# Expert outputs gathered from PSUM after the first of three chunks of graph rows instead of after the third

## The chip, the cores and the metric

One core of a Trainium2 chip runs the whole network in one launch. Its engines are named as in the profile: PE (TensorE, with PEld for its weight loads), DVE (VectorE), ACT (ScalarE), POOL (GpSimd) and SP (SyncE, which only issues DMAs here). The metric is the device time of one execution in microseconds (us).

## What is computed

A small vision tower: Haar tokens, an attention, 8 experts, a recurrent attention, and at last a graph attention that gates 4 experts. Only the last stage is touched. Its core in the reference, with M = 4096 tokens here:

```python
h = (x_flat @ W_gat).reshape(M, HEADS, NUM_EXPERTS)
e = leaky_relu(a_src[src] + a_dst[dst], 0.2)
ee = jnp.exp(e - segment_max(e, dst)[dst])
denom = segment_sum(ee, dst)
agg = segment_sum(h[src] * (ee / denom[dst])[:, :, None], dst) + b_gat
scores = layernorm(agg).reshape(M, HEADS, 4).mean(1)
topk_s, topk_i = top_k(scores, 2);  w = softmax(topk_s)
for ei in range(4):
    g = where(topk_i == ei, w, 0).sum(-1)
    out = out + g[..., None] * (gelu(x @ W1[ei] + b1[ei]) @ W2[ei] + b2[ei])
h = layernorm(h + out)
```

The gates need every edge of the graph. The experts' outputs need only the tokens: they can be worked out at any time before the gates are applied.

## The kernel before

No scheduler orders this part. Each engine has its list of instructions as the code writes it, and engines wait for each other by semaphores (`wait_ge`, `then_inc`). The stage is `graph_and_experts`; these pieces run beside each other.

**The graph.** Each of the 128 partitions holds a sorted list of `PART` = 192 edges, cut into `NCH` = 3 chunks of `CW` = 64. POOL fetches a row of 24 numbers for every edge from `node_table` by indirect DMAs (L2042), 128 rows each, 156 of them in this execution. `rows_of_chunk` on DVE (L2261) waits for the rows of its chunk (L2269), works out maxima and exponents, hands the exponents to ACT (`dif_s`; `weights`, L2106, one Exp), takes them back (`w_s`, L2288), and sums along the list with 20 scans (L2294, L2297). It then waits until all its own scans are counted, and signals `rows_s` (L2300), upon which SP writes the chunk to the DRAM tensor `segment_table` (L2016). When all three chunks are written (L2050), POOL fetches the last row of each token's segment from there, again with indirect DMAs (L2053, 32 of them; `ends_in[0]` counts the first 16, `ends_in[1]` the others).

**The experts.** PE's `layer1(n)` (L2063, n = 0 to 15: four groups g of 1024 tokens by four experts) writes banks 0 to 3, ACT's `hidden(g)` (L2096) applies Gelu to them (L2103) for four experts, and PE's `layer2(g)` (L2073) multiplies by W2 in four steps, numbered 0 to 15 over all groups, each 16 recorded matmuls (L2083) into banks 6 and 7 by turns. DVE takes each step out of PSUM, adding the bias, into `G.xo` (L2420, `state_x` in the trace), 16 instructions. There are only two banks, so PE's step i waits until DVE has emptied step i-2 (`x_s`, L2080), ACT's `hidden(g)` waits for all of `layer2(g-1)` (`l2_mm`, L2102), and DVE's instruction i waits for step i (`l2_mm`, L2419).

**The end.** `merge_half`, `gates_of`, `first_experts` and `last_experts` join the fetched rows with each token's own row, make the gates, and mix the experts' outputs, in two halves of the tokens (`ends_in[0]` opens the first, `ends_in[1]` the second); then a layernorm and the store.

DVE's list before: rows of chunk 0, 1, 2; the 16 instructions that empty PSUM; the first half; the second half. ACT's list: `hidden(0)`, `weights` of chunk 0, 1, 2, `hidden(1)` to `hidden(3)`, then the end. The graph's loop over passes runs once with this input, so only the code behind the loops counts.

In the trace's names `masked_scores` is the Gelu output, `e_w` are W1 or W2, `e_b` a bias, `h_features` the tokens turned around, `gathered` the fetched edge rows and `node_rows` the rows fetched from `segment_table`.

Of the kernel before, what the change touches and what calls it, by code (L numbers as in the profile page):

```python
# [58 lines left out]
CW, NCH = 64, PART // 64  # L59
# [1838 lines left out]
def graph_and_experts(st, G, A):  # L1898
# [79 lines left out]
    def passes_but_last(eng):  # L1978
        return eng.value_load(G.earlier[0:1, 0:1], min_val=0, max_val=MAX_PASSES - 1)

    def half(g):
        return slice(g * H2, (g + 1) * H2)
# [3 lines left out]
    def part_of(e, c):  # L1986
        return G.xo[:, c, e * D:(e + 1) * D]
# [16 lines left out]
    @block.sync  # L2004
    def _(sp):
        sp.wait_ge(G.table_out, 16)
        sp.dma_start(G.far[:, :], A["table"][FAR:FAR + 1, :].to_broadcast([P, ROW])).then_inc(far_in, 16)
        n = passes(sp)
        with sp.Fori(0, n) as k:
            with sp.If(k > 0):  # L2010
                sp.wait_ge(list_free, k)
                load_list(G, A, sp, k, G.raw, list_in)
            for j in range(NCH):
                c = slice(j * CW, (j + 1) * CW)
                sp.wait_ge(rows_s, k * NCH + (j + 1))
                sp.dma_start(A["ends"].rearrange("(p s) f -> p s f", p=P)[:, c, :], R[:, c, :]  # L2016
                             ).then_inc(rows_out, 16)
        for g in range(LG):
            c = slice(g * LC, (g + 1) * LC)
            sp.wait_ge(normed, g + 1)  # L2020
            sp.dma_start(A["out"].rearrange("b t d -> (b t) d").rearrange("(c p) d -> p c d", p=P)[:, c, :],
                         G.tm[:, c, :]).then_inc(out_s, 16)
        sp.wait_ge(out_s, 16 * LG)
# [69 lines left out]
    @block.scalar  # L2093
    def _(act):

        def hidden(g):  # L2096
            for e in range(EXP1):
                n = g * EXP1 + e
                for u in range(2):
                    act.wait_ge(l1_mm, 2 * n + u + 1)  # L2100
                    if g >= 1 and e == 0:
                        act.wait_ge(l2_mm, CPT * g)  # L2102
                    act.activation(HH[:, u, e, :], G.bank[2 * (n % 2) + u][:, :], ACT.Gelu, bias=b1[:, e:e + 1]  # L2103
                                   ).then_inc(gelu_s, 1)

        def weights(k, j):  # L2106
            act.wait_ge(dif_s, k * NCH + (j + 1))
            act.activation(E[:, :, :, :], E[:, :, :, :], ACT.Exp).then_inc(w_s, 1)  # L2108

        def rescale(k, g):  # L2110
            act.wait_ge(nd_s, k * NH + (g + 2))
            act.activation(zz[:, :, half(g), :], zz[:, :, half(g), :], ACT.Exp).then_inc(ne_s, 1)

        def gate(g):
            c = half(g)
            act.wait_ge(sq_a, g + 1)
            act.activation(t16[:, c, :], agg[:, c, :], ACT.Square).then_inc(sq_b, 1)
            act.wait_ge(std_a, g + 1)
            act.activation(s3[:, c], s2[:, c], ACT.Sqrt, bias=G.ln_eps[:, 0:1], scale=1.0 / 16).then_inc(std_b, 1)
            act.wait_ge(ex_a, g + 1)  # L2120
            act.activation(ex[:, c, :], sc[:, c, :], ACT.Exp).then_inc(ex_b, 1)

        def scaled_experts(g, q):

            act.wait_ge(gates_s, g + 1)
            for c in range(g * H2 + q * (H2 // 2), g * H2 + (q + 1) * (H2 // 2)):
                for e in BY_ACT:
                    ins = act.activation(part_of(e, c), part_of(e, c), ACT.Copy, scale=gates[:, c, e:e + 1])  # L2128
            ins.then_inc(scaled_s, 1)

        def squares(g):
            act.wait_ge(mix_s, g + 1)
            act.activation(Y[:, half(g), :], mixed[:, half(g), :], ACT.Square).then_inc(y_s, 1)

        def root(g):
            act.wait_ge(sum_s, g + 1)
            act.activation(ln_std[:, half(g)], ln_sum[:, half(g)], ACT.Sqrt, bias=G.ln_eps[:, 0:1], scale=1.0 / D
                           ).then_inc(lstd_s, 1)

        act.wait_ge(nd_s, 1)  # L2140
        act.activation(zz[:, :, :, :], zz[:, :, :, :], ACT.Exp).then_inc(ne_s, 1)
        last = passes_but_last(act)
        with act.If(last > 0):
            with act.Fori(0, last) as k:
                for j in range(NCH):
                    weights(k, j)
                for g in range(NH):
                    rescale(k, g)
        act.wait_ge(e_in, 80)
        hidden(0)  # L2150
        for j in range(NCH):
            weights(last, j)
        for g in range(1, NG):
            hidden(g)
        rescale(last, 0)
        gate(0)
        scaled_experts(0, 0)
        rescale(last, 1)
        scaled_experts(0, 1)
        gate(1)  # L2160
        squares(0)
        scaled_experts(1, 0)
        scaled_experts(1, 1)
        root(0)
        squares(1)
        root(1)
# [135 lines left out]
    def merge_half(dve, f, k, g):  # L2302
        c = half(g)
        dve.wait_ge(ends_in[g], k * (16 * H2) + 16 * H2)
        f.then(dve.tensor_tensor(N[:, c, :], N[:, c, :], have[:, c].unsqueeze(2).to_broadcast([P, H2, ROW]), ALU.mult))
        f.then(dve.tensor_tensor(N[:, c, 20:24], N[:, c, 20:24],
                                 no[:, c].unsqueeze(2).to_broadcast([P, H2, HEADS]), ALU.add))
        merge(dve, f, c, k * NH + (g + 2))
# [50 lines left out]
    def _(dve):  # L2359
# [5 lines left out]
        last = passes_but_last(dve)  # L2365
        asked = [dve.value_load(G.asked[0:1, j:j + 1], min_val=16, max_val=16 * CW) for j in range(NCH)]
# [28 lines left out]
        with dve.If(last > 0):  # L2395
            with dve.Fori(0, last) as k:
                f = Steps(dve, own, k * PER)
# [15 lines left out]

        f = Steps(dve, own, last * PER)
        nodes_of_list(dve, f)
        for j in range(NCH):
            rows_of_chunk(dve, f, last, j, asked[j])
        for i in range(2 * NT):
            dve.wait_ge(l2_mm, i + 1)  # L2419
            dve.tensor_tensor(G.xo[:, 2 * i:2 * i + 2, :], G.bank[6 + i % 2][:, :].rearrange("p (c f) -> p c f", c=2),  # L2420
                              b2[:, :].unsqueeze(1).to_broadcast([P, 2, EXP1 * D]), ALU.add).then_inc(x_s, 1)
        dve.wait_ge(x_s, 2 * NT)
        merge_half(dve, f, last, 0)
        gates_of(dve, f, 0)
# [128 lines left out]
```

## Time and profile before

| | |
|---|---|
| median of 3 runs | 885.34 us (885.29 to 887.65) |
| the profiled execution | 886.96 us, span 885.1 us |
| DVE busy | 613.6 us (69%) |
| PE busy | 429.7 us (49%) |
| ACT busy | 250.0 us (28%) |
| POOL busy | 194.6 us (22%) |
| last stage, from the first L2233 to the end | 536.9 to 885.1 us |

Busy shares are averages over very different stages. In the last stage no engine is busy throughout, so it is to be read by its waits: what each engine stands at, and which event ends that. All times below are microseconds from the start of the span of that one execution.

### The profile page before, as it was taken

To read this page: it belongs to the slowest core of one execution; us is meant where nothing else is said; L and a number is where in the kernel's file an instruction comes from. 1 tells how busy PE (TensorE), PEld (TensorE's weight loads), DVE (VectorE), ACT (ScalarE), POOL (GpSimd) and SP (SyncE) were. 2 spreads that over 40 slices of the span, in tenths; PEclk is the share of its full clock that TensorE was granted. 3 is DMA by queue.
4 is the path that set the end of the run, shared out by engine and by line. 5 is a ranking of instruction groups with operands and counts; after the bars stand their busy time and mean duration, and the time that the engine had idled before them with its cause. 6 is when DMAs were issued, how large, how long until landed. Compare 5 with 4: busy or idle time off the path is not lost.

```text
span 885.1 us, 10641 instructions
## 1 busy us (share of the span) xinstructions
PE 429.7 (49%) x3533; PEld 333.0 (38%) x3533; DVE 613.6 (69%) x2100; ACT 250.0 (28%) x556; POOL 194.6 (22%) x202
## 2 busy tenths in 40 slices
PE   5994757545573679968778634000000004349200
PEld 5873757524572125545766423000000004247200
DVE  4999999728699899977798787999300524011685
ACT  2599677019002222223001322000000002013254
POOL 0100000000000000001000047777777743720000
PEclk9998797767586679989689856555555555658555
DMA  9100000000000000001000000111011241000002
GB/s 193 33 1 1 2 1 2 8 21 1 3 3 0 1 0 3 1 1 31 1 1 1 1 23 10 10 9 10 9 46 10 10 42 39 10 4 1 1 0 48
DMA packets 26683, 13.14 MB, mean 15 GB/s; under 512 B 21161, under 2 KB 25833, under 8 KB 26353
## 3 DMA queue, kind: packets, MB, share of 16 engines
q1 hardware_dynamic: 17696, 9.04, 4.0%
q0 software_dynamic: 6016, 2.32, 3.7%
q10 hardware_dynamic: 2904, 0.98, 0.7%
q8 instruction: 30, 0.49, 0.2%
q14 instruction: 37, 0.30, 0.1%
HBM read 8.43 MB, written 3.90 MB: 14 GB/s over the span
## 4 chain that ended last, share of the span: by engine, by line
issue 24%; PE 11%; DVE 10%; another core or an unknown queue 4%; ACT 4%; DVEq 0%; ACTq 0%
PE bank L2083 3%; DVE state_x L1775 2%; PE bank L1537 2%; PE bank L2070 1%; ACT state_x L2128 1%; PE bank L1557 1%; DVE state_x L1772 1%; PE bank L1620 1%; PE bank L1609 1%; PE bank L1597 1%; PE bank L1587 1%; ACT masked_scores L2103 1%; DVE segment_rows L2294 1%; DVE xb L2379 1%
## 5 line engine op out<-in xcount | busy, mean ns | idle before, releaser
L2042 POOL DMA_INDIRECT gathered<-node_table,list_src_i x156 | 154.8, 992 | 151.3 <-issue 151.3
L2083 PE MATMUL bank<-e_w,masked_scores 128*128 128x64 f32 x256 | 41.8, 340 | 225.5 <-DVE state_x L2420 207.4
L2083 PEld LDWEIGHTS bank<-e_w,masked_scores 128*128 128x128 f32 x256 | 40.6, 252 | 229.5 <-DVE state_x L2420 207.8
L434 ACT ACTIVATE dst_one_hot<-dst_lo,sign_edges 128x256 bf16<-128x256 bf16 x224 | 90.7, 513 | 15.1 <-PE bank L491 15.1
L491 PE MATMUL bank<-dst_one_hot 128*128 128x128 bf16 x1024 | 72.6, 244 | 38.4 <-DVE dst_one_hot L561 38.4
L491 PEld LDWEIGHTS bank<-dst_one_hot 128*128 128x128 bf16 x1024 | 71.3, 112 | 39.8 <-DVE dst_one_hot L561 39.5
L561 DVE TENSOR_SCALAR dst_one_hot<-dst_hi 128x256 bf16<-128x256 bf16 x512 | 76.1, 378 | 0.3 <-ACT edge_keys_then_tokens L418 0.3
L2420 DVE TENSOR_TENSOR state_x<-bank,e_b 128x512 f32<-128x512 f32 x16 | 10.9, 690 | 75.7 <-remote 39.7
L2108 ACT ACTIVATE edge_weight_and_decay<-edge_weight_and_decay 128x512 f32<-128x512 f32 x3 | 1.9, 629 | 190.5 <-issue 190.5
L2272 DVE TENSOR_TENSOR_SCAN edge_max_so_far<-before_penalty,edge_max_so_far,gathered 128x64 f32<-128x64 f32 x8 | 2.5, 372 | 72.5 <-DMA gathered<-node_table,list_src_i 72.5
L561 DVE TENSOR_SCALAR dst_one_hot<-dst_lo 128x256 bf16<-128x256 bf16 x288 | 42.8, 368 | 0.0
L2259 DVE TENSOR_REDUCE edge_dst<-state_x 128x192 f32<-128x6144 f32 x4 | 41.6, 10411 | 0.1
L1077 ACT ACTIVATE z_then_h<-bank,e_B,e_A 128x512 f32<-128x512 f32 x32 | 23.0, 774 | 63.3 <-PE bank L898 63.3
L2053 POOL DMA_INDIRECT node_rows<-segment_table,segment_end_i x32 | 30.3, 945 | 32.3 <-DMA segment_table<-segment_rows 22.9
L1204 DVE CUSTOM_DVE_ANT_0 rank_prod_then_keyed<-bank,bin_one_hot 128x128 f32<-128x128 f32 x160 | 34.5, 286 | 0.3 <-DVE slot_key L1196 0.3
L2103 ACT ACTIVATE masked_scores<-bank,e_b 128x512 f32<-128x512 f32 x32 | 19.9, 686 | 50.2 <-PE bank L2083 47.0
L876 POOL PARTITION_ALL_REDUCE bin_max_all<-bin_max x1 | 2.0, 1961 | 140.7 <-DVE bin_max L1218 140.7
L2070 PE MATMUL bank<-h_features,e_w 64*128 64x512 f32 x64 | 26.6, 912 | 12.2 <-ACT masked_scores L2103 11.3
L923 PE MATMUL bank<-h_and_v_then_places,rank_prod_then_keyed 128*128 128x192 bf16 x320 | 30.1, 256 | 2.1 <-DVE rank_prod_then_keyed L1264 1.9
L923 PEld LDWEIGHTS bank<-h_and_v_then_places,rank_prod_then_keyed 128*128 128x128 bf16 x320 | 27.9, 102 | 8.5 <-DVE rank_prod_then_keyed L1264 7.3
L456 POOL PARTITION_ALL_REDUCE left_max<-left_keys x1 | 0.4, 352 | 137.1 <-DVE left_keys L582 137.1
L1272 DVE SCALAR_TENSOR_TENSOR res_and_probs_t_then_h2w<-bank,e_low,h_and_v_then_places 128x512 f32<-128x512 f32 x32 | 22.5, 745 | 5.5 <-PE bank L910 5.0
(448 smaller groups left out, 1042.3 us busy)
## 6 DMA issues: line engine op xcount, KB each, us to landing
gathered<-node_table,list_src_i POOLq DMA_INDIRECT x156
segment_table<-segment_rows SPq DMA_DIRECT2D x3, 768.0 KB
dst_one_hot<-in_L_ffn_edge_index SPq DMA_DIRECT2D x2, 1024.0 KB, 6.8
out_dram<-edge_keys_then_tokens SPq DMA_DIRECT2D x4, 256.0 KB, 2.9
images_then_col_weights<-in_x SPq DMA_DIRECT2D x2, 441.0 KB
images_then_col_weights<-in_x ACTq DMA_DIRECT2D x2, 441.0 KB
e_w<-in_L_ffn_W SPq DMA_DIRECT2D x6, 128.0 KB, 3.8
node_rows<-segment_table,segment_end_i POOLq DMA_INDIRECT x32
```

The source lines that it names most:

```text
L434: ins = act.activation(hot[q % 2][:, :, 64 + HOTS + k, :], x, ACT.Sign, bias=edge[:, k:k + 1])
L491: ins = pe.matmul(G.bank[0][:, 0:P], hot[u][:, b, 0:64, i:i + PAIR], hot[u][:, b, 64:P, i:i + PAIR], start=False, stop=True, skip_group_ch ...
L561: ins = dve.tensor_scalar(hot[q % 2][:, :, at + v, :], x, float(v), None, ALU.is_equal)
L923: ins = pe.matmul(sent[:, k * SENT_RANKS:(k + 1) * SENT_RANKS], keyed[:, q % SEND_BUFS, k, i, :], place[:, q % SEND_BUFS, i, :], start=Fal ...
L1077: act.activation(H1[:, n % 2, u, :], G.bank[2 * (n % 2) + u][:, :], ACT.Relu, bias=w.par["B1"][:, q:q + 1], scale=w.par["A1"][:, q:q + 1]) ...
L1204: o.mark(dve.tensor_tensor_reduce(out=prod[:, t, :], in0=count, in1=hot[:, c, :], scale=1.0, scalar=0.0, op0=ALU.mult, op1=ALU.add, accum_ ...
L2042: pool.indirect_dma_start(Gt[:, j, :], None, A["table"], bass.IndirectOffsetOnAxis(ap=G.src_i[:, j:j + 1], axis=0)).then_inc(gat[g // per_ ...
L2053: pool.indirect_dma_start(N[:, c, :], None, A["ends"], bass.IndirectOffsetOnAxis(ap=end_i[:, c:c + 1], axis=0)).then_inc(ends_in[c // H2], 16)
L2070: pe.matmul(G.bank[2 * (n % 2) + u][:, :], W1[r, e, :], G.hT[r, g * TILE:(g + 1) * TILE], start=True, stop=True).then_inc(l1_mm, 1)
L2083: ins = pe.matmul(G.bank[6 + n % 2][:, (u * EXP1 + e) * D:(u * EXP1 + e + 1) * D], HH[:, u, e, h * P:(h + 1) * P], W2[:, e, :], start=True ...
L2103: act.activation(HH[:, u, e, :], G.bank[2 * (n % 2) + u][:, :], ACT.Gelu, bias=b1[:, e:e + 1]).then_inc(gelu_s, 1)
L2259: f.then(dve.tensor_reduce(AD[:, h, :], by_node.rearrange("p c n -> p n c"), AX_X, ALU.add))
```

## The change

On DVE the 16 instructions that empty PSUM move from behind chunk 2 to behind chunk 0. On ACT `hidden(1)` to `hidden(3)` move from behind `weights` of chunk 2 to ahead of `weights` of chunk 1. Nothing is added but one function table load, and nothing is taken out.

```diff
         hidden(0)
-        for j in range(NCH):
-            weights(last, j)
+        weights(last, 0)
         for g in range(1, NG):
             hidden(g)
+        for j in range(1, NCH):
+            weights(last, j)
         rescale(last, 0)
...
-        for j in range(NCH):
-            rows_of_chunk(dve, f, last, j, asked[j])
+        rows_of_chunk(dve, f, last, 0, asked[0])
         for i in range(2 * NT):
             dve.wait_ge(l2_mm, i + 1)
             dve.tensor_tensor(G.xo[:, 2 * i:2 * i + 2, :], G.bank[6 + i % 2][:, :].rearrange("p (c f) -> p c f", c=2),
                               b2[:, :].unsqueeze(1).to_broadcast([P, 2, EXP1 * D]), ALU.add).then_inc(x_s, 1)
+        for j in range(1, NCH):
+            rows_of_chunk(dve, f, last, j, asked[j])
         dve.wait_ge(x_s, 2 * NT)
```

DVE before, from the last scans of chunk 2 to the first half's merge (L147 is the bookkeeping of its own steps):

```order
L2294 SCALAR_TENSOR_TENSOR segment_rows<-edge_weight_and_decay,segment_rows 128x64 x16
L2297 SCALAR_TENSOR_TENSOR segment_rows<-edge_weight_and_decay,segment_rows 128x64 x4
L147 REGISTER_ALU
L2420 TENSOR_TENSOR state_x<-bank,e_b 128x512 x16
L2304 ISA
L2305 TENSOR_TENSOR node_rows<-node_rows,node_has_edges 128x384
```

DVE after, from the last scans of chunk 0 to the first instructions of chunk 1:

```order
L2295 SCALAR_TENSOR_TENSOR segment_rows<-edge_weight_and_decay,segment_rows 128x64 x16
L2298 SCALAR_TENSOR_TENSOR segment_rows<-edge_weight_and_decay 128x64 x4
L147 REGISTER_ALU
L2420 TENSOR_TENSOR state_x<-bank,e_b 128x512 x16
L2270 REGISTER_ALU
L2273 SCALAR_TENSOR_TENSOR edge_max_so_far<-before_penalty,edge_max_so_far,gathered 128x64 x4
L2275 TENSOR_TENSOR edge_score<-gathered,edge_dst 128x256
```

The 16 instructions now stand between the scans of chunk 0 and the rows of chunk 1.

ACT before, from the first `weights` to the exponents of the first half:

```order
L2108 ACT_TABLE_LOAD
L2108 ACTIVATE edge_weight_and_decay<-edge_weight_and_decay 128x512
L2107 REGISTER_ALU
L2108 ACTIVATE edge_weight_and_decay<-edge_weight_and_decay 128x512
L2107 REGISTER_ALU
L2108 ACTIVATE edge_weight_and_decay<-edge_weight_and_decay 128x512
L2103 ACT_TABLE_LOAD
L2103 ACTIVATE masked_scores<-bank,e_b 128x512 x24
L2111 ISA
L2112 ACT_TABLE_LOAD
L2112 ACTIVATE node_z<-node_z 128x2x64
```

ACT after, the same piece:

```order
L2108 ACT_TABLE_LOAD
L2108 ACTIVATE edge_weight_and_decay<-edge_weight_and_decay 128x512
L2103 ACT_TABLE_LOAD
L2103 ACTIVATE masked_scores<-bank,e_b 128x512 x24
L2107 REGISTER_ALU
L2108 ACT_TABLE_LOAD
L2108 ACTIVATE edge_weight_and_decay<-edge_weight_and_decay 128x512
L2107 REGISTER_ALU
L2108 ACTIVATE edge_weight_and_decay<-edge_weight_and_decay 128x512
L2111 ISA
L2112 ACTIVATE node_z<-node_z 128x2x64
```

The 24 Gelus stand ahead of the second and third Exp. A table load for Exp has come behind them, and the one ahead of L2112 is gone. PE's, POOL's and SP's lists are as they were; what SP and POOL issue is released by `rows_s`, and so moves with the chunks on DVE.

## Rows read from the trace of the kernel before

**Rows 1.** The page: span, and DVE's busy tenths in 40 slices of 22.1 us
```profile
span 885.1 us, 10641 instructions
...
DVE  4999999728699899977798787999300524011685
```
**Rows 2.** The chain that ended last: start us, us, what
```profile
747.68 26.95 another core or an unknown queue
...
775.35 12.66 another core or an unknown queue
```
**Rows 3.** DVE's timeline: start us, us, instruction, [idle before <-what ended it]
```profile
633.28 0.32 DVE L2297 TENSOR_TENSOR_SCAN segment_rows<-edge_weight_and_decay 128x64 f32<-128x64 f32 x1 [1.08 <-issue]
685.54 1.24 DVE L2272 TENSOR_TENSOR_SCAN edge_max_so_far<-before_penalty,edge_max_so_far,gathered 128x64 f32<-128x64 f32 x4 [51.94 <-DMA gathered<-node_table,list_src_i]
...
702.59 0.38 DVE L2297 TENSOR_TENSOR_SCAN segment_rows<-edge_weight_and_decay,segment_rows 128x64 f32<-128x64 f32 x1 [1.01 <-issue]
723.49 1.24 DVE L2272 TENSOR_TENSOR_SCAN edge_max_so_far<-before_penalty,edge_max_so_far,gathered 128x64 f32<-128x64 f32 x4 [20.53 <-DMA gathered<-node_table,list_src_i]
...
736.18 1.78 DVE L2294 TENSOR_TENSOR_SCAN segment_rows<-edge_weight_and_decay,segment_rows 128x64 f32<-128x64 f32 x5 [0.31 <-issue]
...
739.12 1.29 DVE L2420 TENSOR_TENSOR state_x<-bank,e_b 128x512 f32<-128x512 f32 x2
...
746.99 0.69 DVE L2420 TENSOR_TENSOR state_x<-bank,e_b 128x512 f32<-128x512 f32 x1 [2.72 <-issue]
774.66 0.69 DVE L2420 TENSOR_TENSOR state_x<-bank,e_b 128x512 f32<-128x512 f32 x1 [26.98 <-remote]
788.03 1.29 DVE L2420 TENSOR_TENSOR state_x<-bank,e_b 128x512 f32<-128x512 f32 x2 [12.68 <-remote]
...
824.87 0.69 DVE L2420 TENSOR_TENSOR state_x<-bank,e_b 128x512 f32<-128x512 f32 x1 [2.72 <-PE bank L2083]
825.70 0.56 DVE L2305 TENSOR_TENSOR node_rows<-node_rows,node_has_edges 128x384 f32<-128x384 f32 x1
...
844.80 0.56 DVE L2305 TENSOR_TENSOR node_rows<-node_rows,node_has_edges 128x384 f32<-128x384 f32 x1
```
**Rows 4.** PE's timeline
```profile
537.33 3.56 PE L2083 MATMUL bank<-e_w,masked_scores 128*128 128x64 f32 x30
541.63 0.49 PE L2083 MATMUL bank<-e_w,masked_scores 128*128 128x64 f32 x2 [0.74 <-issue]
...
755.26 3.79 PE L2083 MATMUL bank<-e_w,masked_scores 128*128 128x64 f32 x32
775.41 3.67 PE L2083 MATMUL bank<-e_w,masked_scores 128*128 128x64 f32 x16 [16.36 <-issue]
...
799.48 7.36 PE L2083 MATMUL bank<-e_w,masked_scores 128*128 128x64 f32 x64
...
812.69 12.15 PE L2083 MATMUL bank<-e_w,masked_scores 128*128 128x64 f32 x64 [0.98 <-ACT masked_scores L2103]
```
**Rows 5.** ACT's timeline: the start of `hidden(2)`
```profile
792.55 2.42 ACT L2103 ACTIVATE masked_scores<-bank,e_b 128x512 f32<-128x512 f32 x4 [38.40 <-PE bank L2083]
```
**Rows 6.** POOL's timeline: last fetch of edge rows; fetches 1, 16 and 32 of the token rows
```profile
719.25 0.94 POOL L2042 DMA_INDIRECT gathered<-node_table,list_src_i  x1 [0.30 <-issue]
743.07 0.94 POOL L2053 DMA_INDIRECT node_rows<-segment_table,segment_end_i  x1 [22.87 <-DMA segment_table<-segment_rows]
...
761.82 0.95 POOL L2053 DMA_INDIRECT node_rows<-segment_table,segment_end_i  x1 [0.30 <-issue]
...
781.83 0.94 POOL L2053 DMA_INDIRECT node_rows<-segment_table,segment_end_i  x1 [0.30 <-issue]
```
**Rows 7.** SP's timeline: issue of the first chunk's store
```profile
643.16 0.33 SPq L2016 DMA_DIRECT2D segment_table<-segment_rows  x1
```
**Rows 8.** SP's timeline: issue of the second chunk's store
```profile
712.47 0.32 SPq L2016 DMA_DIRECT2D segment_table<-segment_rows  x1
```

## Prediction

> **What bounds the kernel now.** I read the slices of the page first [rows 1]: DVE is the busy engine up to about 640 us, and then all engines have holes. So the last 245 us are to be read by waits, and there the timelines of DVE, PE and POOL lie side by side. DVE stands 51.94 us until the edge rows of chunk 1 have landed, and again 20.53 us for those of chunk 2 [rows 3]: up to 723.5 us POOL's fetches are the bound, and they go on whatever DVE does (the last is issued at 719.25 [rows 6]). Chunk 2 is done at 739.0, and two things start together: SP and POOL (store, then 32 fetches from 743.07 to 782.8 [rows 6]) and the experts (739.12 to 825.56 [rows 3]). The experts are the later: the first half's merge starts at 825.70, right behind their last instruction, when its rows have been there for some 60 us. So the experts' 86.4 us lie on the path, next to 72 us in which DVE stood idle a little earlier. That is what the change exchanges.
>
> A second reading matters as much. Within the experts the chain names 26.95 and 12.66 us as an unknown queue [rows 2]. In PE's timeline steps 4 and 5 are through at 757.3 and 759.05, yet DVE's instructions 4 and 5, which need nothing else, start at 774.66 and 788.03 [rows 3, 4]. PE itself goes on as soon as DVE has answered (775.41). So PE's signals reach DVE 17.4 and 29 us after the matmuls. Such late signals stand nowhere in the trace but beside POOL's indirect fetches or within 14 us behind them: after chunk 0 the last scan ends at 633.6 but SP's store, released by DVE's own count of its scans, is issued at 643.16 [rows 3, 7]; after chunk 1 it is 702.97 and 712.47 [rows 3, 8]; chunk 2's scans are still held up by 0.3 us a piece at 736 although the last fetch was issued at 719 [rows 3, 6]. What makes them late the trace does not show. In the change the experts run from 643 on, with fetches beside them up to 720.
>
> **The change part by part.** Sums are made in the profiled execution's time (886.96 us, span 885.1) and brought to the median of 885.34 by taking 1.6 off.
>
> *The end of the kernel, from the end of chunk 2 (call it T2; 739.0 before).* POOL's first fetch starts 4.0 us behind it, the 32nd ends at T2 + 43.7 (782.77), and an indirect fetch lands 3.3 us after its issue ends (720.19 to 723.49 [rows 3, 6]), so the second half's rows are there at about T2 + 46, with 1 us to either side. From the start of the second merge to the end of the span it is 40.3 us (844.80 to 885.1 [rows 1, 3]), plus 1.8 outside the span. With 1.6 off: T2 + 86.5. Does the first half fit in ahead of it? Its 16 fetches end at T2 + 23.7, land by T2 + 27, and DVE needs 19.1 us for it (825.70 to 844.80 [rows 3]): T2 + 46, just in time. But it is now made beside the fetches: some 40 short instructions that wait for each other's count. Before, they ran with POOL idle. If no count is late this costs nothing; at the rate of chunk 0's late counts (9.5 us for its last scans) up to 10. I take 5: **time = T2 + 91.5**. The new time equals the old one for T2 = 793.8: chunk 2 may end 54.8 us later than before at no loss.
>
> *The experts behind chunk 0.* They start when DVE is through with chunk 0, at 643.1, 96.0 us earlier than before. Without late signals: step 4 ends at 757.3, DVE's 0.7 us, step 6 of 3.67, DVE again, step 7 of 3.67, so `hidden(2)` would start at about 765.4 and not at 792.55 [rows 3, 4, 5], 27.1 us earlier. So the experts need 59.3 us if no signal is late and 86.4 with the delays of before. ACT's 24 Gelus and one load of the Gelu table come with them as they did (the load stands behind the wait for `l2_mm` in both). The load of Exp comes right behind the last Gelu, while DVE is in chunk 1: hidden, and if it were not, 1.3 us. Nothing else waits on ACT's list: `weights(1)` needs chunk 1, which DVE makes after the experts anyway.
>
> With late signals: step by step as before but 96.0 earlier, steps 4 and 5 reach DVE at 678.6 and 692.0. There the likeness ends, since before the fetches were over at 783 and everything flowed from 788 on; now they go on for 28 us more. I let steps 6 and 7 come at the same 13.4 us distance (774.66 to 788.03): 705.4 and 718.8. Then `hidden(2)` starts, and from there to the end of the experts it was 33.1 us (792.55 to 825.6), most of it now behind the last fetch; for what is still late up to 14 us after it I add 5. **Experts end at 757.** The spread: if steps come 4 us faster or slower, 8 us; if PE has the slower of its two paces for steps 8 to 11 (64 matmuls took 7.36 us at 799, and 12.15 at 813 [rows 4]), 5 us more.
>
> *Chunks 1 and 2 behind them.* Their rows have landed by then (723.5), so neither waits for POOL. Chunk 2 took 15.6 us (723.49 to 739.1) with some late counts, and the scans at their own pace would save some 3; chunk 1 with many late ones took 26.9 (685.54 to 712.47). With POOL idle I take 14 each, 28. T2 = 785, and the time is 785 + 91.5 = **876 us**. Both stores on SP's queue come behind their own chunk; the one of chunk 1 no longer has 27 us ahead of the next, but each takes only 4 us, and POOL waits for the last alone.
>
> **Rivals.** *No late signals for PE.* That the same steps 0 and 1 ran beside the fetches at 537.3 to 542.1 with a hole of only 0.74 us in PE [rows 4] speaks for it; that DVE's counts were late in all three chunks speaks against. Experts end at 643.1 + 59.3 = 702.4, chunk 1 as before 26.9 to 729.3, chunk 2 15.6 to 744.9, time 836. The Trainium skill, page "Advanced Engine Details and Errata", section "DMA Bandwidth Details", puts the overhead of a semaphore increment on trn2 at about 1 cycle, and its page "SBUF — State Buffer", section "SBUF: two separate sides", says that only the port pair shared by DVE and GpSimd contends and that PE never waits on anyone. By these rules this rival would come true; the 17.4 us between PE's matmul and DVE's start are against them here.
>
> *Late once.* The same 27.1 us are lost and no more, since the disturbance does not grow with the time spent beside the fetches: experts end at 729.5, chunks at 757.5, time 849. For it: in each place before, the delay in sum was 10 to 30 us. Against it: in the one long case it ended when the fetches did.
>
> *Held until the fetches are over: slower.* If beside the long run of edge fetches PE's signals come at none at all (step 4 waits not 17.4 us but until 14 us behind the last landing, 737.4, as chunk 2's scans suggest), DVE's instruction 4 starts at 737.4 instead of 774.66. What follows step 4 without late signals is 825.6 - 757.3 - 27.1 = 41.2 us, so the experts end at 778.6, T2 = 806.6 and the time is 898. The point from which this decides is T2 = 793.8, experts at 766: one further late step of 9 us beyond my forecast.
>
> *The change does not act.* That would need chunk 0 to end later than 723, or the experts to be hidden already. Neither: chunk 0 waits for no fetch, and DVE's row at 825.70 follows L2420 by 0.1 us. I give it 2%, at 885.
>
> **How the numbers follow.** My forecast, late signals all along the fetches, has 0.42, with 860 to 892 as its own range (steps 4 us apart either way, chunks 12.8 or 15.6, the first half 0 or 10 late); about 0.33 of it is faster than before, 0.07 within 0.3% (about what a measurement of this kernel can tell from no change) and 0.02 beyond. No late signals 0.22, late once 0.20, held until the end 0.14, no effect 0.02. So faster 0.75, the same 0.09, slower 0.16. The range 832 to 893 takes in the first two rivals with a few us for each and leaves out most of the slower one, and the fastest edge: some 0.18. The forecast is 876 us.
>
> **What would show it.** In the new profile: L2420's first instruction on DVE at 643, and its fifth at 679 (17 us after PE's step 4), at 662 for the rival without late signals, at 737 for the slow one. The last L2420 at 757, against 702 or 779. Then chunk 1 without a wait for DMA. POOL's first L2053 fetch at T2 + 4, and DVE's second merge at T2 + 46 to 56 waiting for DMA or for its own counts. The edge fetches themselves must still end near 720; if DVE's moved instructions slow POOL, everything behind 723 moves with them.

## The result, and the profile after

| | median us | lowest to highest | runs |
|---|---|---|---|
| before | 885.57 | 883.60 to 887.65 | 10 |
| after | 901.56 | 895.87 to 905.42 | 10 |

The changed kernel is slower: the ratio is 1.0174, 95% interval 1.0149 to 1.0199. Its profiled execution took 901.75 us with a span of 899.9.

The page of after answers to [rows 1]. In DVE's strip (40 slices of 22.5 us) the hole behind 640 us has not been filled but has grown: from 630 to 765 us six slices in a row have 0 or 1, where before had 3, 0, 0, 5, 2 and 4.

```profile
span 899.9 us, 10641 instructions
...
DVE  4999999637698999967888769997000001370486
...
L2420 DVE TENSOR_TENSOR state_x<-bank,e_b 128x512 f32<-128x512 f32 x16 | 11.0, 691 | 136.2 <-remote 58.1
```

The last line is a costliest group: 16 instructions of 11.0 us in all, with 136.2 us of idle time ahead of them. DVE's timeline shows where these lie; it answers to [rows 3] (start us, us, instruction, idle before and what ended it).

```profile
643.10 1.29 DVE L2420 TENSOR_TENSOR state_x<-bank,e_b 128x512 f32<-128x512 f32 x2 [9.61 <-remote]
664.00 0.69 DVE L2420 TENSOR_TENSOR state_x<-bank,e_b 128x512 f32<-128x512 f32 x1 [19.61 <-remote]
708.79 0.69 DVE L2420 TENSOR_TENSOR state_x<-bank,e_b 128x512 f32<-128x512 f32 x1 [44.10 <-issue]
738.40 0.69 DVE L2420 TENSOR_TENSOR state_x<-bank,e_b 128x512 f32<-128x512 f32 x1 [28.91 <-remote]
...
779.94 0.69 DVE L2420 TENSOR_TENSOR state_x<-bank,e_b 128x512 f32<-128x512 f32 x1 [2.72 <-PE bank L2083]
780.55 1.22 DVE L2273 TENSOR_TENSOR_SCAN edge_max_so_far<-before_penalty,edge_max_so_far,gathered 128x64 f32<-128x64 f32 x4
...
793.31 1.23 DVE L2273 TENSOR_TENSOR_SCAN edge_max_so_far<-before_penalty,edge_max_so_far,gathered 128x64 f32<-128x64 f32 x4 [0.23 <-DVE segment_rows L2298]
...
804.75 1.10 DVE L2298 TENSOR_TENSOR_SCAN segment_rows<-edge_weight_and_decay,segment_rows 128x64 f32<-128x64 f32 x4
831.12 0.56 DVE L2306 TENSOR_TENSOR node_rows<-node_rows,node_has_edges 128x384 f32<-128x384 f32 x1 [25.27 <-DMA node_rows<-segment_table,segment_end_i]
...
859.61 0.56 DVE L2306 TENSOR_TENSOR node_rows<-node_rows,node_has_edges 128x384 f32<-128x384 f32 x1
```

Beside it PE's timeline (as [rows 4]) and ACT's (as [rows 5]):

```profile
644.41 7.09 PE L2083 MATMUL bank<-e_w,masked_scores 128*128 128x64 f32 x32 [103.04 <-DVE state_x L2420]
710.87 4.36 PE L2070 MATMUL bank<-h_features,e_w 64*128 64x512 f32 x8 [59.37 <-issue]
...
732.55 13.91 PE L2083 MATMUL bank<-e_w,masked_scores 128*128 128x64 f32 x64
```
```profile
708.84 1.28 ACT L2103 ACT_TABLE_LOAD   x1 [88.04 <-issue]
710.13 2.42 ACT L2103 ACTIVATE masked_scores<-bank,e_b 128x512 f32<-128x512 f32 x4
...
724.89 0.69 ACT L2103 ACTIVATE masked_scores<-bank,e_b 128x512 f32<-128x512 f32 x1 [4.21 <-remote]
729.80 0.69 ACT L2103 ACTIVATE masked_scores<-bank,e_b 128x512 f32<-128x512 f32 x1 [4.22 <-remote]
746.56 2.42 ACT L2103 ACTIVATE masked_scores<-bank,e_b 128x512 f32<-128x512 f32 x4 [16.07 <-PE bank L2083]
...
751.11 1.27 ACT L2103 ACTIVATE masked_scores<-bank,e_b 128x512 f32<-128x512 f32 x2 [0.44 <-PE bank L2070]
```

PE is through with steps 2 and 3 at 651.5, since 644.41 and 7.09 make 651.50; one step is 3.67 [rows 4], so step 2 ended at about 648.1. DVE gets step 2 at 664.0, 16 us late, and step 3 at 708.79, 57 us late. ACT, which waits for the same count of four steps before `hidden(1)`, starts at 708.84. Two engines that wait for one count set off 0.05 us apart: it is the count that is late, and neither DVE nor ACT. The last edge fetch was issued at 718.87:

```profile
718.87 0.94 POOL L2042 DMA_INDIRECT gathered<-node_table,list_src_i  x1 [0.30 <-issue]
```

The next step, number 4, reaches DVE at 738.40, but its signal was hardly held up: PE only began it at 732.55 and was through with it at about 736.2 (3.67 a step [rows 4]). What kept PE so long is `hidden(1)`. It could not start before the late count at 708.84, and then its eight Gelus took 20.4 us (710.13 to 730.49), since PE and ACT hand banks 0 to 3 to and fro here, and ACT waited 4.2 us for a signal ahead of each of the last three; the eight of `hidden(2)` took 5.8 us (746.56 to 752.38). So signals still came late until 729.80, 11 us after the last fetch.

From 739 on nothing is late, until the token fetches start at 809.95. The function table load behind the Gelus is hidden, as predicted; it takes the place of the one ahead of L2112, so that there is in fact no load more than before. Chunks 1 and 2 take 25.2 us together (780.6 to 805.9); before, with late counts, 26.9 and 15.6.

### The profile page after: what moved, and what is told of

The parts are those of the page before. It is cut to its first block, busy times and chain, and to the rows that moved or that the text cites. A ratio compares the mean times of both kernels' runs of the same rounds, so it can differ in the third digit from the quotient of the medians.

```text
span 899.9 us, 10641 instructions
## 1 busy us (share of the span) xinstructions
PE 437.1 (49%) x3533; PEld 337.3 (37%) x3533; DVE 612.5 (68%) x2100; ACT 249.9 (28%) x556; POOL 194.4 (22%) x202
## 4 chain that ended last, share of the span: by engine, by line
DVE 19%; issue 14%; PE 13%; ACT 3%; another core or an unknown queue 3%; POOL 2%; DMA 1%; DVEq 0%; ACTq 0%; POOLq 0%
PE bank L2083 5%; DVE edge_dst L2260 2%; DVE state_x L1775 2%; PE bank L1537 2%; POOL node_rows L2053 2%; PE bank L2070 1%; DVE state_x L2258 1%; DVE segment_rows L2295 1%; ACT state_x L2128 1%; PE bank L1557 1%; DVE state_x L1772 1%; PE bank L1620 1%; PE bank L1609 1%; ACT masked_scores L2103 1%
## 5 line engine op out<-in xcount | busy, mean ns | idle before, releaser
L2420 DVE TENSOR_TENSOR state_x<-bank,e_b 128x512 f32<-128x512 f32 x16 | 11.0, 691 | 136.2 <-remote 58.1
L2083 PE MATMUL bank<-e_w,masked_scores 128*128 128x64 f32 x256 | 45.4, 364 | 104.2 <-DVE state_x L2420 103.0
L2083 PEld LDWEIGHTS bank<-e_w,masked_scores 128*128 128x128 f32 x256 | 44.6, 276 | 108.3 <-DVE state_x L2420 103.2
L2070 PE MATMUL bank<-h_features,e_w 64*128 64x512 f32 x64 | 32.7, 962 | 78.5 <-issue 62.2
L2070 PEld LDWEIGHTS bank<-h_features,e_w 64*128 64x128 f32 x64 | 14.4, 284 | 93.5 <-issue 68.7
```

The source lines that it names most:

```text
L2070: pe.matmul(G.bank[2 * (n % 2) + u][:, :], W1[r, e, :], G.hT[r, g * TILE:(g + 1) * TILE], start=True, stop=True).then_inc(l1_mm, 1)
L2083: ins = pe.matmul(G.bank[6 + n % 2][:, (u * EXP1 + e) * D:(u * EXP1 + e + 1) * D], HH[:, u, e, h * P:(h + 1) * P], W2[:, e, :], start=True ...
```

## Experiments: what makes the signals late

The theory after the result: POOL's indirect fetches hold up the semaphore counts of the other engines, and the longer they go on without a break the more. The rivals were POOL being busy at all, many small transfers of any kind, and PE being slow for a reason of its own.

**Chunks 1 and 2 without indirect fetches.** The rows of the two chunks come by four plain DMAs of SP, issued early, so they are other rows.

```diff
-            for g in range(fold):
+            for g in range(per_chunk):
...
+        for j in range(1, NCH):
+            for a in range(2):
+                c = slice(j * CW + 32 * a, j * CW + 32 * a + 32)
+                sp.dma_start(Gt[:, c, :], A["table"].rearrange("(p s) f -> p s f", p=P)).then_inc(gat[j], 16)
```

> The changed kernel, but POOL fetches only the 64 columns of chunk 0. The rows of chunks 1 and 2 come by four plain DMAs that SP issues before the loop, so they are other rows than the edges ask for (the data differ, the work does not). From about 602 us to the token fetches POOL has nothing to do. Theory (the edge fetches make PE's signals late): L2420 runs from 643 to about 702 with no idle time of 10 us or more, chunks 1 and 2 end near 728, and the kernel takes about 824 us. Rival (the signals are late because of what PE, ACT and DVE do there, whoever else works): the last L2420 stays near 780 and the time near 900.

Measured: 804.03 us, ratio 0.9061 (0.9034 to 0.9089). DVE's timeline of it:

```profile
626.18 0.86 DVE L2305 TENSOR_TENSOR_SCAN segment_rows<-edge_weight_and_decay 128x64 f32<-128x64 f32 x4
627.19 1.29 DVE L2427 TENSOR_TENSOR state_x<-bank,e_b 128x512 f32<-128x512 f32 x2
631.65 0.69 DVE L2427 TENSOR_TENSOR state_x<-bank,e_b 128x512 f32<-128x512 f32 x1 [3.17 <-PE bank L2087]
635.06 0.69 DVE L2427 TENSOR_TENSOR state_x<-bank,e_b 128x512 f32<-128x512 f32 x1 [2.72 <-PE bank L2087]
...
681.83 0.69 DVE L2427 TENSOR_TENSOR state_x<-bank,e_b 128x512 f32<-128x512 f32 x1 [2.72 <-PE bank L2087]
```

The experts take 55.3 us (627.2 to 682.5) where after took 137.5. No instruction of them waits for "remote". They also start 16 us sooner: chunk 0's last scans stand in one piece and its own count is not late, which the expected 824 had left out, and the experts take 4 us less than the 59 expected.

**The same, with POOL kept busy** by 180 writes of 128x512 numbers into a scratch tile, each waiting for the one before.

```diff
+            for i in range(180):
+                pool.iota(pool_scratch[:, :], [[1, 512]], base=0, channel_multiplier=0).then_inc(scratch_s, 1)
+                pool.wait_ge(scratch_s, i + 1)
             pool.wait_ge(rows_out, 16 * NCH * k + 16 * NCH)
```

> As the kernel with plain DMAs for the rows of chunks 1 and 2, but POOL runs 180 iotas into a scratch tile in place of the fetches left out, so it is busy without issuing a DMA. Theory that the transfers or their descriptors are the cause: PE's signals are on time, last L2420 near 702, about 824 us. Rival that a busy POOL is enough: L2420 has idle times of 20 us and more again and the kernel takes about 900 us.

Measured: 807.21 us, 0.9097 (0.9074 to 0.9121). POOL's group of instructions in 590 to 800 us, then two rows of DVE:

```profile
L2057 POOL IOTA pool_scratch<- 128x512 int32 x180 | 100.5, 558 | 12.2
```
```profile
626.13 1.29 DVE L2432 TENSOR_TENSOR state_x<-bank,e_b 128x512 f32<-128x512 f32 x2
...
679.38 0.69 DVE L2432 TENSOR_TENSOR state_x<-bank,e_b 128x512 f32<-128x512 f32 x1 [2.72 <-PE bank L2092]
```

53.9 us for the experts. A busy POOL, whose every instruction posts a count, does not make signals late.

**The same, with 92 small plain DMAs of SP** (128 x 96 bytes each, from fixed rows) in place of POOL's fetches, issued from the end of chunk 0 on.

```diff
+                if j == 0:
+                    for q in range(CW, 2 * CW + 28):
+                        sp.dma_start(Gt[:, q, :], A["table"].rearrange("(c p) f -> p c f", p=P)[:, q % NC, :]
+                                     ).then_inc(gat[q // CW], 16)
```

> The changed kernel with the 92 fetches of chunks 1 and 2 issued by SP as plain DMAs of the same size (128 rows of 96 bytes each, fixed addresses, other data), from the end of chunk 0 on. If small transfers and their landing counts hold up PE's signals whoever issues them, L2420 has idle times of 20 us or more while they run, and the time is above 850. If it is POOL's own part in an indirect fetch, the signals are on time: last L2420 near 702, time near 824.

Measured: 805.38 us, 0.9077 (0.9039 to 0.9114). SP's timeline and DVE's:

```profile
623.90 45.22 SPq L2020 DMA_DIRECT2D gathered<-node_table  x92
```
```profile
623.59 1.29 DVE L2430 TENSOR_TENSOR state_x<-bank,e_b 128x512 f32<-128x512 f32 x2
...
678.56 0.69 DVE L2430 TENSOR_TENSOR state_x<-bank,e_b 128x512 f32<-128x512 f32 x1 [2.72 <-PE bank L2090]
```

55.7 us. As many transfers of the same size, issued 0.49 us apart and so more than twice as dense as POOL's 1.25, leave the signals alone.

**POOL issues the transfers, but as plain ones** (again fixed rows).

```diff
+                        else:
+                            pool.dma_start(Gt[:, j, :], A["table"].rearrange("(c p) f -> p c f", p=P)[:, j % NC, :]
+                                           ).then_inc(gat[g // per_chunk], 16)
```

> After, but the fetches of chunks 1 and 2 are issued by POOL as 92 plain DMAs of the same 128 x 96 bytes from fixed rows (other data), no list of indices; chunk 0's stay indirect. If it is the indirection that makes signals late, the experts flow: 643.1 to about 698, chunks 1 and 2 behind them, end of chunk 2 at about 725, time about 821. If any transfer that POOL issues does it, as in after: the experts' instruction 4 stands for tens of us behind PE and the time is 890 to 902 (sooner by as much as the plain ones are issued faster than 1.25 us apart).

Measured: 801.90 us, 0.9044 (0.9001 to 0.9087). POOL's timeline and DVE's:

```profile
600.99 48.75 POOL L2047 DMA_DIRECT2D gathered<-node_table  x92
```
```profile
624.74 1.29 DVE L2424 TENSOR_TENSOR state_x<-bank,e_b 128x512 f32<-128x512 f32 x2
629.20 0.69 DVE L2424 TENSOR_TENSOR state_x<-bank,e_b 128x512 f32<-128x512 f32 x1 [3.17 <-PE bank L2087]
...
642.98 0.69 DVE L2424 TENSOR_TENSOR state_x<-bank,e_b 128x512 f32<-128x512 f32 x1 [9.68 <-PE bank L2087]
```

They were issued 0.53 us apart and over at 649.7, so they cover chunk 0's scans and the first eight of the experts' instructions. In after these are the ones that suffered: step 2 was 16 us late and step 3 57, here they are on time. So it is the indirect form that does it. The plain transfers also took fixed rows, in order, where the indirect ones take rows scattered over the table, and they went 0.53 us apart and not 1.25; which part of the indirect form matters, these kernels do not tell. The Trainium skill, page "DMA: Bandwidth & Descriptors", section "SWDGE vs HWDGE vs iDMA", says that direct and indirect DMAs from GpSimd both get their descriptors from software on it. By that alone the two would be alike; for signals of the other engines they are not.

**Pauses between the fetches.** All fetches stay as after has them; POOL only waits now and then until those issued have landed. Three kernels: behind every fourth, eighth and sixteenth fetch of chunks 1 and 2.

```diff
                                                 ).then_inc(gat[g // per_chunk], 16)
+                    if g >= per_chunk:
+                        pool.wait_ge(gat[g // per_chunk], 16 * ASK * (g % per_chunk + 1))
```

(a group `g` is four fetches; the second and third kernel add `g % 2 == 1` and `g % 4 == 3` to the condition)

> After, but in chunks 1 and 2 POOL waits after every fourth indirect fetch until these four have landed (23 groups of about 7.5 us in place of 5, the last landing at about 780 in place of 723). If late signals come from a backlog that grows with fetches in flight, and drain in each gap, the experts run from 643 to about 705 in spite of the fetches, chunk 2 waits for its rows until 780, ends at 794, time about 889. If every fetch holds signals up whatever stands behind it, the experts are held until about 790 and end at 830, time about 950. If lateness goes with the share of time in which POOL fetches (four fifths of before's), something between.

> After, with a wait for landing behind every eighth fetch of chunks 1 and 2 (with every fourth the pauses were 2.3 us each, signals were on time and the experts took 56.6 us). If a pause of 2.3 us in 12 drains what eight fetches held up, the experts run from about 633 to 690 again, the rows of chunk 2 land at about 748 (723 plus 11 pauses), chunk 2 ends at 761, and with 94 us behind it the time is about 856. If four is the most that a pause drains, the experts end some 30 us later but still ahead of the rows or soon behind: end of chunk 2 761 to 785, time up to 880.

> The same behind every sixteenth fetch: a pause of 2.3 us in 22, 5 pauses beside the experts. If the backlog drains at any pause, the rows of chunk 2 land at about 736 and, the experts being over by 700 to 715, chunk 2 ends at 750, time about 845. If lateness grows with the number of fetches between pauses, some of the experts' instructions start 10 us late or more, the experts end at 720 to 760, time 845 to 880. Unlike after in either case: with no pause it is 902.

| pause behind | experts, us | time, us | ratio to before |
|---|---|---|---|
| every 4th | 632.7 to 689.3: 56.7 | 879.87 | 0.9926 (0.9892 to 0.9960) |
| every 8th | 640.2 to 735.2: 95.0 | 851.42 | 0.9604 (0.9560 to 0.9647) |
| every 16th | 640.9 to 778.0: 137.1 | 902.51 | 1.0156 (1.0103 to 1.0209) |
| none (after) | 643.1 to 780.6: 137.5 | 901.56 | 1.0174 (1.0149 to 1.0199) |

The kernel with a pause behind every eighth varied most: 845.71, 851.42, 855.94 and 859.12 us. The time and the ratio in the table are of the first three (with the fourth the median is 853.68, the figure in the next expectation). The timeline is of the fourth, so its 95.0 us for the experts may be some us more than in the others.

One pause in POOL's timeline of the first kernel (fetches 4 and 5 of a row of such), and the third and fourth expert instruction on DVE there:

```profile
635.97 0.94 POOL L2042 DMA_INDIRECT gathered<-node_table,list_src_i  x1 [0.30 <-issue]
639.28 0.94 POOL L2042 DMA_INDIRECT gathered<-node_table,list_src_i  x1 [2.37 <-DMA gathered<-node_table,list_src_i]
```
```profile
637.13 0.69 DVE L2422 TENSOR_TENSOR state_x<-bank,e_b 128x512 f32<-128x512 f32 x1 [3.17 <-issue]
640.55 0.69 DVE L2422 TENSOR_TENSOR state_x<-bank,e_b 128x512 f32<-128x512 f32 x1 [2.72 <-PE bank L2085]
...
716.32 1.24 DVE L2275 TENSOR_TENSOR_SCAN edge_max_so_far<-before_penalty,edge_max_so_far,gathered 128x64 f32<-128x64 f32 x4 [26.98 <-DMA gathered<-node_table,list_src_i]
```

The same two instructions with a pause behind every eighth fetch, and then behind every sixteenth:

```profile
660.40 0.69 DVE L2422 TENSOR_TENSOR state_x<-bank,e_b 128x512 f32<-128x512 f32 x1 [18.89 <-remote]
675.16 0.69 DVE L2422 TENSOR_TENSOR state_x<-bank,e_b 128x512 f32<-128x512 f32 x1 [14.07 <-remote]
```
```profile
662.51 0.69 DVE L2422 TENSOR_TENSOR state_x<-bank,e_b 128x512 f32<-128x512 f32 x1 [20.30 <-remote]
706.61 0.69 DVE L2422 TENSOR_TENSOR state_x<-bank,e_b 128x512 f32<-128x512 f32 x1 [43.41 <-remote]
```

The same fetches, the same order of the experts, only pauses of some 2.3 us added: with one behind four fetches all the experts' signals are on time, with one behind sixteen it is as if there were none. I had expected sixteen to help (845 to 880); it did not at all, so a pause does not simply clear what has piled up. With four, the rows become the bound instead: DVE waits 27 us for chunk 1 and 45 for chunk 2 (889 us had been expected for this case, 879.87 measured). Eight is between, on both counts, and comes out best. Its time is near the 856 expected, though by another way: the experts took 95 us and not 57, but chunks 1 and 2 followed them at 12.8 us each with their rows there.

**Before, with the pauses behind every eighth fetch,** to tell the worth of the pauses from that of the change.

> Before, with the wait for landing behind every eighth fetch of chunks 1 and 2, and the experts where before has them. It says what the change itself is worth once signals come through: changed and with these pauses the kernel took 853.7. Here the rows of chunk 2 land at about 748 in place of 723.5, chunk 2 ends at 761, and what follows is before's 146.3 us with its own late signals of the token fetches: 907. If pauses were what made the kernel faster, and not where the experts stand, it would be 854 to 870.

Measured: 912.98 us, 1.0316 (1.0280 to 1.0351). DVE's timeline has the rows of chunk 2 later, and the experts take 85.4 us (to 850.0), as they did in before:

```profile
751.86 1.23 DVE L2274 TENSOR_TENSOR_SCAN edge_max_so_far<-before_penalty,edge_max_so_far,gathered 128x64 f32<-128x64 f32 x4 [37.90 <-DMA gathered<-node_table,list_src_i]
...
764.54 1.29 DVE L2422 TENSOR_TENSOR state_x<-bank,e_b 128x512 f32<-128x512 f32 x2
...
849.27 0.69 DVE L2422 TENSOR_TENSOR state_x<-bank,e_b 128x512 f32<-128x512 f32 x1 [2.72 <-PE bank L2085]
```

The time expected was 907. So pauses alone cost 3.2%. On top of them the change is worth 62 us (912.98 to 851.42); without them it loses 16. The order is sound, and what spoils it is the indirect fetches beside it.

**Before's own 27 us.** The 32 token rows behind chunk 2 are fetched by SP as plain DMAs (from fixed rows), all else as before.

```diff
-            for c in range(NC):
-                pool.indirect_dma_start(N[:, c, :], None, A["ends"],
...
+        sp.wait_ge(rows_out, 16 * NCH * n)
+        for c in range(NC):
+            sp.dma_start(N[:, c, :], A["ends"].rearrange("(p s) f -> p s f", p=P)[:, c, :]
+                         ).then_inc(ends_in[c // H2], 16)
```

> Before, but the 32 rows behind chunk 2 are fetched by SP as plain DMAs from fixed rows in place of POOL's indirect ones (other data). My reading of before's own trace: the experts' 86.4 us hold 27.1 us of signals made late by those fetches. So the last L2420 ends at about 739 + 59 = 798 and the time is 27 us below before, about 860. If PE's steps were slow there for another reason, the experts end at 825 as before and the time is 887.

Measured: 856.17 us, 0.9672 (0.9643 to 0.9700), 29 us below before. DVE's first and last of the experts:

```profile
738.45 1.29 DVE L2420 TENSOR_TENSOR state_x<-bank,e_b 128x512 f32<-128x512 f32 x2
...
794.01 0.69 DVE L2420 TENSOR_TENSOR state_x<-bank,e_b 128x512 f32<-128x512 f32 x1 [2.72 <-PE bank L2083]
```

56.3 us in place of 86.4: the prediction's reading of [rows 2] was right, and its 59.3 us for undisturbed experts were 3 us too many.

## Experiments: a better place for the experts

**Four instructions early.** Instructions 0 and 1 stand behind chunk 0, 2 and 3 behind chunk 1, the others as before; ACT's list is unchanged.

```diff
+        rows_of_chunk(dve, f, last, 0, asked[0])
+        keep(0)
+        keep(1)
+        rows_of_chunk(dve, f, last, 1, asked[1])
+        keep(2)
+        keep(3)
+        rows_of_chunk(dve, f, last, 2, asked[2])
+        for i in range(4, 2 * NT):
+            keep(i)
```

> The kernel before, with L2420's instructions 0 and 1 moved behind chunk 0, and 2 and 3 behind chunk 1; the other twelve and all of ACT's list stay. Theory: these four need only PE's steps 0 to 3, whose signals have all of the 685 to 712 us to arrive, so DVE does not wait for them; ACT starts hidden(1) at 730 instead of 747, the steps up to 7 are through before PE's signals get late again at about 755, and the kernel takes 865 to 875 us. Rival: the lateness starts again as soon as the token fetches do, nothing is gained beyond step 5, and the time stays within 883 to 888.

Measured: 876.44 us, 0.9875 (0.9855 to 0.9896). That is just above the 865 to 875 expected. It takes from the early start what PE has ready, and does not wait for PE there: step 3's count has 61 us to arrive (PE is through at 651.1), until DVE is there at 712. Behind chunk 2 the signals are late as in before:

```profile
766.46 0.69 DVE L2418 TENSOR_TENSOR state_x<-bank,e_b 128x512 f32<-128x512 f32 x1 [17.72 <-remote]
790.30 1.29 DVE L2418 TENSOR_TENSOR state_x<-bank,e_b 128x512 f32<-128x512 f32 x2 [23.14 <-remote]
```

**Spread over the second half.** The first half's merge and mix need only instructions 0 to 7. So 8 to 15 go behind it and between the second half's steps, and ACT's last Gelu list behind the first half's work.

```diff
+        keep_all(4, 5, 6, 7)
+        dve.wait_ge(x_s, NT)
         merge_half(dve, f, last, 0)
         gates_of(dve, f, 0)
         first_experts(0)
+        keep_all(8, 9)
         merge_half(dve, f, last, 1)
+        keep_all(10, 11)
         last_experts(0)
-        gates_of(dve, f, 1)
+        gates_of(dve, f, 1, lambda: keep_all(12, 13))
+        keep_all(14, 15)
+        dve.wait_ge(x_s, 2 * NT)
```

> Before, with the experts' 16 instructions spread: 0 and 1 behind chunk 0, 2 and 3 behind chunk 1, 4 to 7 behind chunk 2, 8 and 9 behind the first half's merge and mix (which need only 0 to 7), 10 and 11 behind the second merge, 12 and 13 inside the second half's gates, 14 and 15 behind them; ACT's last Gelu list comes behind the first half's work. If the late signals are borne because DVE has other work while they are under way, the second merge starts at about 790 (its rows' landing, T2 + 46) in place of 834.6 in the version with four early, and the rest is 40 us plus 4 to 10 for six interleaved instructions: 835 to 845. If late signals hold the first half too (its merge waits for its own counts beside the fetches), up to 860. Slower than 876 only if ACT's list stalls behind PE.

Measured: 850.38 us, 0.9599 (0.9573 to 0.9624). DVE's timeline:

```profile
767.85 0.56 DVE L2307 TENSOR_TENSOR node_rows<-node_rows,node_has_edges 128x384 f32<-128x384 f32 x1 [17.32 <-DMA node_rows<-segment_table,segment_end_i]
...
791.01 0.22 DVE L2345 TENSOR_TENSOR gate_scores<-gate_scores,gate_s 128x64 f32<-128x64 f32 x1 [2.60 <-remote]
...
799.41 1.29 DVE L2422 TENSOR_TENSOR state_x<-bank,e_b 128x512 f32<-128x512 f32 x2
800.61 0.55 DVE L2307 TENSOR_TENSOR node_rows<-node_rows,node_has_edges 128x384 f32<-128x384 f32 x1
```

The first half's work starts as soon as its rows are there. It takes 31.5 us beside the fetches (767.85 to 799.4) where undisturbed it was 19.1 [rows 3]; those 12 us are why it is 850 and not 835 to 845. The expectation had up to 860 for the case that late signals hold up the first half too.

**The same with two waits for landing among the token fetches,** behind the 16th and the 24th.

```diff
+                if c in (15, 23):
+                    pool.wait_ge(ends_in[c // H2], 16 * (c % H2 + 1))
```

> The version with the experts' instructions spread over the second half, with two waits for landing among POOL's 32 fetches of token rows (behind the 16th and the 24th). In that version the first half's merge and mix took 31.5 us beside the fetches in place of 19.1. If each pause lets the late counts through, the first half takes some 22 us and ends at about 790, the second half's rows land 4.6 us later at about 792, and the time is 3 to 8 us below 850.4. If counts stay late in spite of two pauses, the time is 850 to 855.

Measured: 846.54 us, 0.9549 (0.9534 to 0.9564). The first half still takes 29.3 us (766.19 to 795.46) where 22 had been expected with signals on time, so two pauses let little more through, as the sixteens above would say. The gain of some 0.5% is small, and the two intervals are only just apart. This is the fastest kernel here that still fetches the rows that the edges ask for, 4.5% below before; those at 802 to 807 us use other rows.

## Why the prediction was wrong

**The signals' delay: the step that failed.** The prediction let steps 4 and 5 reach DVE with the delays of before (678.6, 692.0), took 13.4 us a step for the next and let the experts end at 757. The bases of this were two delays beside 40 us of fetches. Steps 2 and 3 it took to be on time, as in before, where the token fetches had only begun at 743.07 when DVE took them at 743.58 and 746.99 [rows 3, 6]. In the new place the edge fetches had gone on since long before and went on for 76 us more, and there steps 2 and 3 were already 16 and 57 us late. So `hidden(1)` started at 708.84 and, slowed itself, let PE begin step 4 only at 732.55; DVE had it at 738.40 and not at 678.6. The experts ended at 780.6, 23.6 us beyond the forecast. That a late signal was worth as much in the new place as in the old had no row behind it.

**The rival that came near** is "held until the fetches are over", given 0.14. It set step 4 at 737.4 (738.40), the end of the experts at 778.6 (780.6), the end of chunk 2 at 806.6 (805.9) and the time at 898 (901.56). That its numbers fit so well is in part luck. It had steps 2 and 3 on time, PE through with step 4 early, and that signal held until 14 us behind the last landing. In fact step 3's count came at 708.79, 10 us before the last fetch was issued, so signals are not held until the fetches are over; and step 4 came when it did because PE had only just done it.

The Trainium skill's figure of about 1 cycle for a semaphore increment on trn2 (page "Advanced Engine Details and Errata", section "DMA Bandwidth Details") stood behind the rival without late signals, 836. It stands there among figures of the DMA engines, so it may not be meant for a count that PE posts. Beside plain DMAs and a busy POOL the runs show nothing against it, beside indirect fetches a count came 57 us late.

**The break-even point held.** Chunk 2 was to end by 793.8; it ended 12.1 us beyond it, the tail was 2.8 us longer than forecast, and the time rose by 16.0.

**Chunks 1 and 2** were taken as 14 us each; they took 12.6 each.

**The tail** was put at T2 + 91.5 after 1.6 had been taken off, so T2 + 93.1 in a profiled execution. It was 95.9 (901.75 less 805.85). The first half was there sooner than thought (T2 + 25.3, not 27), but its merge took 28.5 us where I had 19.1 and 5 for late counts.

**The sum**: 876 + 23.6 (experts) - 2.8 (chunks) + 2.8 (tail) = 899.6, against 901.56. Of the 2.0 that are left, 1.4 come from the 1.6 taken off at the start: before's profiled execution lay 1.6 above its median, this one only 0.2.

**The range** ended at 893. It was cut there because the slow rival was given 0.14. The rows that should have given it more were on the table: step 5 came at 788.03, 5 us after the last fetch had been issued [rows 3, 6], so the 13.4 us between steps 4 and 5 were where the fetches ended and no pace that could be carried into the middle of a longer run of them.

## What to carry to other kernels

Before you move work that engines hand to each other into an idle stretch, ask what else runs in that stretch; here the idle was made by POOL's indirect fetches, and exactly these hold up the hand-overs. Put there only what is ready already or what nobody waits for soon, and let the engine pick up a late signal behind other work; or break up the fetches (a 2.3 us wait for landing behind every fourth to eighth), and weigh that against the fetches' own length. When a delay in a trace has no known cause, treat its size as unknown in a new place, and let the worst reading of it have its share of the range.

## What the runs showed of the hardware

- Beside POOL's indirect fetches (128 rows of 96 bytes each, 1.25 us apart) counts come late: PE's by 16 and 57 us in after, and DVE's own, behind chunk 0, by 9.6. 92 plain DMAs of the same size from SP (0.49 us apart) or from POOL (0.53 us apart), both from fixed rows, and 180 busy POOL instructions of 558 ns, did nothing of the kind.
- It depends steeply on pauses: one of 2.3 us behind 4 fetches and the experts take 56.7 us, behind 8 95.0, behind 16 137.1, without 137.5. What in the chip does it stays open: the runs tell the kind of transfer and the effect of pauses, not the path on which the counts come. Whether a pause helps because POOL rests, or because the fetches in flight have landed, was not tried, nor were fetches of fewer rows.
- After the last fetch it takes a while to recover: ACT still waited 4.2 us for a signal at 729.80, 11 us after the fetch had been issued, and step 4's came some 2 us after PE's last matmul of it.
- The length of the run of fetches alone does not make a signal late. In before they had run from 518.19 on, for 167 us, when DVE began chunk 1 at 685.54 [rows 3]. Yet its first instructions and 15 scans came without a late count (the scans took 0.29 us each, as undisturbed ones do); only the next scan waited, and then all of that chunk:

```profile
692.39 4.39 DVE L2294 TENSOR_TENSOR_SCAN segment_rows<-edge_weight_and_decay,segment_rows 128x64 f32<-128x64 f32 x15
697.68 0.38 DVE L2294 TENSOR_TENSOR_SCAN segment_rows<-edge_weight_and_decay,segment_rows 128x64 f32<-128x64 f32 x1 [0.90 <-issue]
```

It looks as if lateness also needs many counts posted close together. No run here varies their number, so this is not shown.
